# A sparse two-layer graph attention: order of loads, lists, weight products and the last pair's chain

**Profile.** One profiled execution on the slowest core, in us unless ns is written; L12 is line 12 of the kernel. 1 busy time (PEld: TensorE's weight loads), 2 busy tenths in 40 slices (PEclk: granted clock), 3 DMA queues, 4 the chain that ended last, 5 costly groups with the idle time before them and its releaser, 6 DMA issues. The chain is left out here.

```text
span 213.7 us, 3831 instructions
## 1 busy us (share of the span) xinstructions
PE 166.2 (78%) x1130; PEld 141.4 (66%) x1130; DVE 123.6 (58%) x586; ACT 99.0 (46%) x285; POOL 141.2 (66%) x217
## 2 busy tenths in 40 slices
PE   0578999968928998678475777959896699998950
PEld 0366789857927986667454556848786589897840
DVE  1279459617614686689874304545748564766633
ACT  2001622747601666764776124624538363654651
POOL 5089494898885889887000289898888989893000
PEclk9999999999975999999998599997999958999998
DMA  6999971222221243543111232333334344352113
GB/s 178 290 322 323 337 227 49 64 84 81 70 75 48 80 135 86 140 133 90 59 49 52 98 94 81 87 85 91 81 100 127 97 126 117 107 146 55 57 41 106
DMA packets 20983, 24.93 MB, mean 117 GB/s; under 512 B 2016, under 2 KB 17888, under 8 KB 20960
## 3 DMA queue, kind: packets, MB, share of 16 engines
q0 software_dynamic: 4608, 12.59, 22.0%
q1 hardware_dynamic: 16352, 12.06, 19.1%
HBM read 20.45 MB, written 4.19 MB: 115 GB/s over the span
## 5 line engine op out<-in xcount | busy, mean ns | idle before, releaser
L1059 PE MATMUL PS<-M,xt 128*128 128x256 f32 x128 | 39.9, 466 | 4.7 <-ACT xt L453 2.9
L350 POOL DMA_INDIRECT xd<-in_x,d_row x32 | 32.0, 999 | 12.9 <-DVE d_row L678 7.8
L803 DVE CUSTOM_DVE_ANT_0 prod<-Q,xd,d_none 128x256 f32<-128x256 f32 x64 | 28.6, 484 | 17.6 <-DMA xd<-x_rows,d_row 17.6
L1166 PE MATMUL PS<-WvT,y_sb 128*128 128x256 f32 x128 | 35.7, 402 | 3.8 <-ACT y_sb L529 1.9
L1059 PEld LDWEIGHTS PS<-M,xt 128*128 128x128 f32 x128 | 28.6, 235 | 10.4 <-ACT xt L453 3.8
L350 POOL DMA_INDIRECT xd<-x_rows,d_row x32 | 31.3, 977 | 5.3 <-issue 5.3
L345 POOL MEMSET pause<- 128x320 bf16 (+1 forms) x86 | 33.8, 393 | 0.1
L355 POOL DMA_INDIRECT xo<-x_rows,e_row x16 | 15.4, 965 | 23.2 <-DMA x_rows<-X 20.7
L1166 PEld LDWEIGHTS PS<-WvT,y_sb 128*128 128x128 f32 x128 | 21.9, 191 | 8.0 <-ACT y_sb L532 2.8
L1154 PE MATMUL PS<-ident,both_rows 128*128 128x128 f32 x64 | 19.0, 297 | 8.6 <-DVE both_rows L844 8.4
L865 DVE SCALAR_TENSOR_TENSOR X<-PS,inv,X 128x256 f32<-128x256 f32 x32 | 15.3, 477 | 17.5 <-PE PS L1166 17.5
(11 more groups left out here) (120 smaller groups left out, 298.6 us busy)
## 6 DMA issues: line engine op xcount, KB each, us to landing
adj_words<-in_adj SPq DMA_DIRECT2D x4, 1024.0 KB, 9.8
X<-in_x SPq DMA_DIRECT2D x2, 1024.0 KB, 12.9
x_rows<-X SPq DMA_DIRECT2D x7, 256.0 KB
out<-X SPq DMA_DIRECT2D x7, 256.0 KB
W<-in_L_gnn_Wq SPq DMA_DIRECT2D x2, 256.0 KB
W<-in_L_gnn_Wk SPq DMA_DIRECT2D x2, 256.0 KB
xd<-in_x,d_row POOLq DMA_INDIRECT x32, 3.1
W<-in_L_gnn_Wv SPq DMA_DIRECT2D x2, 256.0 KB
```

The source lines that it names most:

```text
L350: pool.indirect_dma_start(xd[:, t, k, :], None, rows, bass.IndirectOffsetOnAxis(ap=d_row[:, t, k:k + 1], axis=0)).then_inc(d_in[t], 16)
L803: dve.tensor_tensor_reduce(out=prod[:, S * j + k, :], in0=Q[:, t, :], in1=xd[:, t, k, :], op0=ALU.mult, op1=ALU.add, scale=-1.0, scalar=d_ ...
L1059: last = nc.tensor.matmul(PS[:, 7, j * D:j * D + D], xt[:, z % 2, j, h, :], M[:, z // PAIRS, h, :], start=(h == 0), stop=(h == H - 1))
L1166: last = nc.tensor.matmul(projected_into(j), y_sb[:, n % 2, j, h, :], WvT[:, layer, h, :], start=(h == 0), stop=(h == H - 1))
```

**Timings so far.**

| what | value |
|---|---|
| median of three runs | 217.41 us |
| profiled execution, its own time / its span | 215.41 / 213.7 us |
| TensorE, VectorE, ScalarE, GpSimd busy, share of the span | 78%, 58%, 46%, 66% |
| mean granted TensorE clock | 0.94 |
| gather of direct rows from x, issue to landing (median) | 3.1 us |
| first gather of layer 1 begins | 121.53 us |

**Computes.**

```python
def layer(x, adjacency, Wq, Wk, Wv):              # x: 2048 x 256 f32, adjacency: 2048 x 2048 bool
    q, k, v = x @ Wq.T, x @ Wk.T, x @ Wv.T
    mask = adjacency.T
    scores = jnp.where(mask, q @ k.T, -1e30)
    attn = jnp.where(mask, jax.nn.softmax(scores, axis=1), 0.0)
    return attn @ v

x = _layernorm(x + layer(x, adj, L0_Wq, L0_Wk, L0_Wv))
x = _layernorm(x + layer(x, adj, L1_Wq, L1_Wk, L1_Wv))
```

**Change tried.** SyncE loads a quarter of x ahead of the third quarter of the adjacency. TensorE makes the first two transposes and the first projection of queries ahead of the third packing, and writes all index words at once. GpSimd builds the ownership tiles 0 to 7 without gathers in between, and 8 to 15 before the gathers of tiles 6 and up. VectorE makes the first half's list ahead of the second half's codes, and waits for each direct row set by itself. Setup transposes four pairs ahead and no longer five; three weight products move to other places. In the last pair, the scatter, the edge tops and VectorE's part that needs them stand ahead of the older pair's projections and residuals. The fills shrink from two of 6 to one of 3 in a step, and a fill of 2 is added in setup.

```diff
-SETUP = 5
+SETUP = 4
-BUSY = 6
         def list_bank(h):
-            return 4 - 2 * h
+            return 5 - 3 * h
 # SyncE
             adjacency(0)
             adjacency(1)
-            adjacency(2)
             ... wq[0], wk[0]
-            sp.dma_start(X0[:, 0:T // 2, :], ...).then_inc(s["x_in"], 16)
+            rows_in(0, QT, "x_first_in")
+            adjacency(2)
             adjacency(3)
-            sp.dma_start(X0[:, T // 2:T, :], ...).then_inc(s["x_rest_in"], 16)
+            rows_in(QT, HT, "x_in")
+            rows_in(HT, T, "x_rest_in")
 # GpSimd
             for t in range(3):
                 direct(x, t, LONG)
-            ownerships(0, 1, 2)
-            direct_row(x, 3, 0)
-            ownerships(3, 4)
-            direct_row(x, 3, 1)
-            ownerships(5, 6, 7)
+            ownerships(0, 1, 2, 3, 4, 5, 6, 7)
+            direct(x, 3)
+            pool.wait_ge(s["listed"], 1)
+            overflow(x, 0)
+            overflow(x, 1)
             pool.wait_ge(s["directs"], 2)
             direct(x, 4)
-            pool.wait_ge(s["listed"], 1)
-            for t in range(3):
+            overflow(x, 2)
+            overflow_row(x, 3)
+            ownerships(8, 9)
+            direct_row(x, 5, 0)
+            ownerships(10, 11)
+            direct_row(x, 5, 1)
+            ownerships(12, 13)
+            overflow_row(x, 4)
+            ownerships(14, 15)
+            overflow(x, 5)
+            for t in (6, 7):
+                direct(x, t)
                 overflow(x, t)
-            ... tiles 5 to 8, with ownerships(8) to (15) one by one among the gathers of 6, 7, 8
+            pool.wait_ge(s["directs"], QUARTERS)
             pool.wait_ge(s["listed"], 2)
-            overflow(x, 8)
-            pool.wait_ge(s["directs"], QUARTERS)
-            for t in range(9, T):
+            for t in range(HT, T):
                 overflow(x, t)
                 direct(x, t)
 # VectorE
-            overflow_codes(1)
             what_edges_get(0)
+            overflow_codes(1)
 ...
-                if k == 0:
-                    dve.wait_ge(d_in[t], 16 * S * (layer + 1))
+                dve.wait_ge(d_in[t][k], 16 * (layer + 1))
 # VectorE, last pair
                 tops(layer, p, 0, 1)
                 moments_of(layer, p - 2)
-                residual(layer, p - 1, 0)
+                edge_product(layer, p, 1)
+                edge_scores(layer, p, 1, 2)
                 below_top(layer, p, 0, 1)
                 inverses(layer, p, 0, 1)
+                both(layer, p, 0)
+                residual(layer, p - 1, 0)
                 residual(layer, p - 1, 1)
-                both(layer, p, 0)
-                edge_product(layer, p, 1)
-                edge_scores(layer, p, 1, 2)
+                product(layer, p, 1, 0)
 ...
 # TensorE, setup (words for all quarters first)
             pack_part(0)
+            busy(2)
             pack_part(1)
-            pack_part(2)
             pe.wait_ge(s["w_first"], 32)
             product(0, 4)
+            pe.wait_ge(s["x_first_in"], 16)
+            transposes(0)
+            transposes(1)
+            pe.wait_ge(s["m_sb"], 1)
+            queries(0)
+            pack_part(2)
+            offsets(0)
+            queries(1)
+            pack_part(3)
+            lists(0)
             pe.wait_ge(s["x_in"], 16)
-            transposes(0)
-            pe.wait_ge(s["m_sb"], 1)
-            offsets(0)
-            transposes(1)
-            queries(0)
-            pack_part(3)
             transposes(2)
-            queries(1)
-            transposes(3)
-            lists(0)
 ...
 # TensorE, pairs
                     if last_pair(p):
-                        scatter(layer, p, a, b)
+                        break
                     if among(p - 1):
                         projected(layer, p - 1, 0)
-                    if layer == 1 and z is None:
-                        pe.wait_ge(s["xt_sb"], 2 * PAIRS)
-                        busy(BUSY)
 ...
                     if layer == 1 and z is None:
-                        busy(BUSY)
+                        pe.wait_ge(s["xt_sb"], 2 * PAIRS)
+                        busy(3)
 ...
                 p = PAIRS - 1
+                scatter(layer, p, 0, 1)
+                tops_of_edges(layer, p, 0, 1)
+                projected(layer, p - 1, 0)
+                scatter(layer, p, 1, 2)
+                projected(layer, p - 1, 1)
                 sums(layer, p, 0)
                 projected(layer, p, 0)
                 if layer == 1:
-                    busy(BUSY)
-                scatter(layer, p, 1, 2)
+                    busy(3)
                 tops_of_edges(layer, p, 1, 2)
```

More of the change, by code:

```diff
@@ L172, in edges_and_dense @@
         PS = ctx.enter_context(nc.psum_tensor("PS", [P, 8, BANK], F32))
-        names = """w_first w_in x_in x_rest_in memsets consts dc packed chained directs counted off_ps off_read shifts
+        names = """w_first w_in x_first_in x_in x_rest_in memsets consts dc packed chained directs counted off_ps off_read shifts
             dist_ready own_ready own_t_ps own_t_sb l_ps listed over_ready flag m_ps m_sb xt_ps xt_sb q_ps q_sb
@@ L184, in edges_and_dense @@
         pause = sb("pause", [P, BANK], BF16)
-        d_in = [sem(f"d_in{t}") for t in range(T)]
+        d_in = [[sem(f"d_in{t}_{k}") for k in range(S)] for t in range(T)]
         o_in = [sem(f"o_in{t}") for t in range(T)]
@@ L275, in _ @@
         def _(sp):
-            half_rows = N // 2
             def adjacency(c):
@@ L282, in adjacency, with rows_in @@
                              adj[:, at_q:at_q + QT * P // 4].rearrange("(t p) n -> p t n", p=P)).then_inc(a_in[c], 16)
+            def rows_in(t0, t1, name):
+                sp.dma_start(X0[:, t0:t1, :], x[P * t0:P * t1, :].rearrange("(t p) d -> p t d", p=P)).then_inc(s[name], 16)
             adjacency(0)
             adjacency(1)
-            adjacency(2)
             for i, w in enumerate((wq[0], wk[0])):
                 sp.dma_start(W[:, 0, i, :, :], w.rearrange("(h p) d -> p h d", p=P)).then_inc(s["w_first"], 16)
-            sp.dma_start(X0[:, 0:T // 2, :], x[0:half_rows, :].rearrange("(t p) d -> p t d", p=P)).then_inc(s["x_in"], 16)
+            rows_in(0, QT, "x_first_in")
+            adjacency(2)
             adjacency(3)
-            sp.dma_start(X0[:, T // 2:T, :], x[half_rows:N, :].rearrange("(t p) d -> p t d", p=P)).then_inc(s["x_rest_in"], 16)
+            rows_in(QT, HT, "x_in")
+            rows_in(HT, T, "x_rest_in")
             for n, i, w in ((0, 2, wv[0]), (1, 0, wq[1]), (1, 1, wk[1]), (1, 2, wv[1])):
@@ L350, in direct_row @@
                 pool.indirect_dma_start(xd[:, t, k, :], None, rows,
-                                        bass.IndirectOffsetOnAxis(ap=d_row[:, t, k:k + 1], axis=0)).then_inc(d_in[t], 16)
+                                        bass.IndirectOffsetOnAxis(ap=d_row[:, t, k:k + 1], axis=0)).then_inc(d_in[t][k], 16)
             def overflow_row(rows, t):
@@ L381, in _ @@
                 direct(x, t, LONG)
-            ownerships(0, 1, 2)
-            direct_row(x, 3, 0)
-            ownerships(3, 4)
-            direct_row(x, 3, 1)
-            ownerships(5, 6, 7)
+            ownerships(0, 1, 2, 3, 4, 5, 6, 7)
[3 more added lines that the diff above has]
+            overflow(x, 1)
             pool.wait_ge(s["directs"], 2)
             direct(x, 4)
-            pool.wait_ge(s["listed"], 1)
-            for t in range(3):
-                overflow(x, t)
[L392 to L411, removed]
+            overflow(x, 2)
[10 more added lines that the diff above has]
+                direct(x, t)
+                overflow(x, t)
+            pool.wait_ge(s["directs"], QUARTERS)
             pool.wait_ge(s["listed"], 2)
-            overflow(x, 8)
-            pool.wait_ge(s["directs"], QUARTERS)
-            for t in range(9, T):
+            for t in range(HT, T):
                 overflow(x, t)
@@ L479, in _ @@
             rows_turned(1)
+            queries(0)
             distances(0)
-            queries(0)
+            queries(1)
             rows_turned(2)
-            queries(1)
+            own_turned(0)
+            queries(2)
+            own_turned(1)
             rows_turned(3)
[L485 to L489, removed]
             distances(1)
             queries(3)
-            queries(4)
+            weights(0, 4, WvT, 2)
             def exponents(layer, p, a, b):
@@ L562, in _ @@
                         summed(layer, p - 1, 0, 2)
-                    if layer == 0 and p == 4:
-                        weights(1, 6, WvT, 4)
                     if among(p - 3) and not last_pair(p):
@@ L580, in _ @@
                         own_turned(3)
+                    if layer == 0 and p == 4:
                         weights(1, 7, M, 3)
+                    if layer == 0 and p == 5:
+                        weights(1, 6, WvT, 4)
                 p = PAIRS - 1
@@ L584, in _ @@
                 normal(layer, p - 2)
-                roots(layer, p - 1, 0, 2)
```

(85 more changed lines are left out.)

**Effect.** Change in run time: -7.8%.

The changed kernel took 202.13 us (median of 10 runs, 198.72 to 208.07), and the kernel before 220.01 us beside it (10 runs, 215.4 to 224.59). The ratio is 0.922 with a 95% interval of 0.913 to 0.931.

The account below looks back on a forecast made before the run. GpSimd's gather issue (1.51 us each) and TensorE's program-order wait for the last ownership tile were taken to set layer 0's end. Gains 1 + 4 + 1.2 + 2.7 = 8.9 us off 217.4 gave 208.5 us, 204.5 to 213 in 8 of 10.

Parts of the forecast that it names:

- TensorE stands at the second list product until the last ownership tile: Layer 0, second half's list: product ends at 65.7 us, VectorE idles 6.37 us, GpSimd waits 2.10 us; both waits go.
- The last pair comes about 4 us nearer to the last gather: End of layer 0: pairs now keep up with GpSimd's gathers, bringing the last pair about 4 us nearer the last one.
- The first lists must wait for x, the weight product and two projections, which costs GpSimd about 2 us early: Setup: a loss of about 2 us for GpSimd, as the first lists come behind this work.
- Six more pauses cost 2.3 us: GpSimd in layer 0: a loss from six more pauses of 0.38 us each, 2.3 us.
- The last gather moves only about 1 us: End of layer 0: GpSimd's last gather comes only about 1 us sooner.
- sum of 8.9 us: Whole kernel: 1 + 4 + 1.2 + 2.7 us of gains, taken off 217.4 us.
- The last pair's chain is 1.2 us shorter: Last pair of layer 0: its chain no longer stands behind an older projection of about 1.1 us; gain about 1.2 us.
- Layer 1's tail gains 2.7 us: Behind layer 1's last gather: two fills of 1.34 us and half of a third go, about 2.7 us; GpSimd's pace stays.
- TensorE falls to half speed with fewer fills: Counter-case: products twice as long, tail's serial products each about 1 us longer, first lists cost 4 us; about 218 us; no separate chance.

**Why the prediction was right in direction and wrong in size.**

The main cause of the gain is that layer 0's lists come sooner, in two separate ways. Of the 15.7 us between the profiled spans (213.7 and 198.0 us) 12.8 lie before layer 1's first gather (121.53 to 108.76 us). 6.4 of them are the pairs' lag behind GpSimd's gathers, which GpSimd's new order removes; 6.5 are GpSimd's last gather of layer 0, which moves from 100.40 to 93.87 us because GpSimd waits less for the other engines. Two runs part the two: with GpSimd's old order put back alone the last gather still comes at 95.07 us, 5.3 us sooner than before, but the lag is back at 4.1 us; with GpSimd's new order alone in the old kernel the last gather comes 1.5 us later than before and the lag is gone.

- **"TensorE stands at the second list product until the last ownership tile": right.** VectorE's idle time there falls from 6.37 to 0.64 us. With GpSimd's old order put back alone it is 6.46 us and the kernel takes 207.8 us in place of 202.1. With the new order alone in the old kernel it is 0.64 us and the last pair begins 4.5 us sooner; the time, 212.8 us where the old kernel took 219.2 beside it, leans the same way, but the interval of its ratio (0.959 to 1.001) reaches to no change. TensorE's sums of the pair before had their operands at 58.05 us and began at 65.57, because the list product stood ahead of them in TensorE's program. The Trainium skill (PSUM — Partial Sum Buffer, section Engine vs sequencer instructions) says that matmuls start and complete in program order; the trace agrees with these 7.5 us.
- **"The last pair comes about 4 us nearer to the last gather": the right mechanism, too small.** It was 6.4 us: from 3.69 us after the last gather's issue to 2.69 us before it. The last pair goes tile by tile, and behind the gathers of its first tile, tile 14, three more are issued. The term was sized as though the pair could at best meet the last gather. Both runs on GpSimd's order show that the order decides it: 4.09 us after the last gather with the old order, 2.3 us before it with the new order alone.
- **"The first lists must wait for x, the weight product and two projections, which costs GpSimd about 2 us early": the step that failed.** GpSimd did not wait longer there but less. Up to its last gather of layer 0 it waited 15.9 us for other engines before the change and 8.1 us after it: 5.3 us and then nothing for the two lists, 2.8 and 0.9 us for the distances of which it makes the first ownership tile, 7.8 and 7.2 us for its first row numbers. Of this the prediction had counted the 2.10 us for the second list alone; the 3.15 us for the first list stand in no term of it. The work put ahead of the list was costed at the lengths of before (3.62 us for a projection, 1.1 us for four transposes); the projection took 1.89 us, the transposes 0.60 (1.06 in four other runs with the same fill). With the adjacency's third quarter put back ahead of the weights and x, the wait for the distances is 6.2 us, the first overflow gather is 5.0 us later, and the kernel takes 205.9 us. Without the fill of 2 matmuls in setup that wait is 3.0 us and the gather 2.1 us later. These two do not simply add up to the 8.0 us by which the first overflow gather came sooner (29.78 in place of 37.76 us): it also stands two gathers earlier in GpSimd's list, and with the old list it came at 32.55 us. What TensorE's and VectorE's new order gave in setup is not shown by a run of its own. VectorE now makes the second half's codes behind the first list (28.79 to 33.1 us); ahead of it, as before, they would hold the list back by some 4 us, which is an estimate from these rows.
- **"Six more pauses cost 2.3 us": right.** Up to the last gather of layer 0 it is 43 pauses of 17.6 us in place of 37 of 15.2, so 2.4 us more.
- **"The last gather moves only about 1 us": wrong by the step above.** The waits gave 7.8 us and the pauses took 2.4, which is 5.4 of the measured 6.5 us; gathers and ownership tiles were 1.2 us shorter in sum. Nor does the 1 us follow from the prediction's own terms: 2.1 us won against 2 and 2.3 lost make 2.2 us later. In the sum of 8.9 us this term was 5.5 us too small and the lag's 2.4, while the 1.2 us for the last pair's chain did not come.
- **"The last pair's chain is 1.2 us shorter": not in layer 0.** From the last pair's first product to its last norm it is 15.59 us, and was 15.45. The order does what was forecast, and the second tile's maximum comes 1.3 us sooner after the start, but the projection behind it gives this back. From 99 to 107 us TensorE's mean granted clock was 0.60, against 0.77 in the matching stretch of before (112 to 120 us), and the last projection took 2.07 us in place of 1.54. It took 2.04 to 2.08 us in all five runs with the last pair's new order, and 1.13 to 1.54 us in the three with the old one, so this is no accident of one execution; why the clock falls there stays open.
- **"Layer 1's tail gains 2.7 us": near in sum, by luck.** From layer 1's first gather to the last norm it is 85.65 us in place of 88.86, 3.2 us less, but two errors met in it. The two fills of 1.34 us and half of a third that the prediction counts are 3.35 us and not 2.7, and the tail behind the last gather lost still more, 4.8 us, as the last pair's order counts in layer 1. Against that, GpSimd's pace did not stay: the gathers gave back 1.6 us (73.89 in place of 72.31 us from first to last), with twelve of the 48 at 1.02 to 1.22 us where all but two took about 0.96 to 1.00 before. Why those took longer stays open. With the old fills alone the tail is 2.0 us longer, with the old order alone 2.5 us, of which 0.9 us is a slower last projection. The times lean the same way: 201.9 and 203.5 us are 0.945 and 0.954 of the kernel before beside them, where the changed kernel is 0.922, though only the second is clear of it.
- **"TensorE falls to half speed with fewer fills": not shown, and it weighed little.** From layer 1's first gather to its last norm the mean granted clock is 0.93 in both kernels, and the last projection of layer 1 kept its 1.13 us; one earlier projection took 1.70 us. Layer 0's tail did slow, by about 1.2 us (the second tile's sums to their copy 1.55 us in place of 0.89, its projection to the residual 2.11 in place of 1.58), but there neither kernel has fills.

**What to carry to other kernels.**

When an engine with a fixed list waits for a slow producer, as TensorE did for the ownership tiles, everything behind it in the list waits too; put what the producer owes ahead of work that has time, and look for the lag it leaves at the far end, here 38 us later. Take the length of moved matmuls with care: the same projection took 3.62 or 1.89 us in the two orders of the setup, so a sum in a setup stage needs both lengths as its bounds. Where a bottleneck engine's start depends on a list, write down all that it waits for up to the stage's end, and from when the operands can be in memory: 15.9 us of waits stood in the trace here, the forecast named 2.1 of them and missed the larger gain, and the place of one 1 MB load was worth 5 us.

**What the runs showed of the hardware.**

The granted clock reads 1.00 in the setup of both kernels (20 to 36 us before, 15.2 to 24 us after), while equal projections take 3.62 and 1.89 us there; by the length of the rows TensorE ran at the lower of its two levels (1.2 and 2.4 GHz) until about 36 us in the kernel before and until about 15 us in the changed one (from 24 to 32 us it fell again, there with a granted clock of 0.59). In all eight profiled setups the first weight product took 3.67 to 3.78 us, so each began at the lower level. The Trainium skill (TensorE: Matmul & The Clock Gate, section What's actually happening) calls the throttled state the default and says that activity releases it; the slow start of all eight setups agrees with the first, while the long slow stretch of the kernel before is not explained by the second. The Trainium skill (TensorE: Matmul & The Clock Gate, section Seeing it yourself) warns that the trace's clock events have been unreliable; the 1.00 beside 3.62 us agrees.

What kept TensorE low for so long in the kernel before is open: it was busy 15.6 of the 16 us from 20 to 36 us and stayed slow, while the changed kernel without the fill reached 1.97 us for its second projection at 23 us.
